# Column scores broadcast straight from the score weights, and four row blocks loaded behind the stores

**Profile.** How to read it: one execution, slowest core, us unless ns; L and a number is a source line. 1 busy time by engine, 2 the same in 40 slices (tenths; PEclk the granted TensorE clock), 3 DMA queues, 4 the chain that set the end, 5 groups by cost and what they waited for, 6 DMA issues and landing times.

```text
span 323.8 us, 6184 instructions
## 1 busy us (share of the span) xinstructions
PE 306.2 (95%) x2235; PEld 223.2 (69%) x2237; DVE 219.3 (68%) x326; ACT 185.4 (57%) x286; POOL 104.7 (32%) x111
## 2 busy tenths in 40 slices
PE   8999978773999998999999999999999999999996
PEld 4899965571633432566666666467777779999996
DVE  5779989950353469999999983799999887010101
ACT  1639987253621166999999951179999776000000
POOL 2010012237246567855888633435400000000000
PEclk9999999996999999999999999999999999999999
DMA  8999899999999757439989985100343366430112
GB/s 252 409 408 420 331 400 404 310 303 378 393 413 367 256 198 271 165 118 358 318 305 321 371 275 184 35 10 17 120 133 130 128 186 211 142 120 0 34 35 64
DMA packets 29611, 75.22 MB, mean 232 GB/s; under 512 B 6506, under 2 KB 13068, under 8 KB 28428
## 3 DMA queue, kind: packets, MB, share of 16 engines
q1 hardware_dynamic: 19588, 56.19, 47.7%
q0 software_dynamic: 9728, 18.37, 16.5%
q10 hardware_dynamic: 264, 0.26, 0.2%
HBM read 71.89 MB, written 19.15 MB: 281 GB/s over the span
## 4 chain that ended last, share of the span: by engine, by line
PE 87%; DMA 5%; DVE 4%; ACT 2%; issue 1%; DVEq 0%; POOLq 0%; ACTq 0%
PE ps L618 33%; PE ps L650 18%; PE ps L630 18%; PE ps L432 6%; PE ps L561 5%; DMA ring<-adj_t,slot_idx 2%; DMA adj_t<-den_now 2%; PE ps L449 2%; DVE big L1025 2%; ACT big L690 1%; PE ps L503 1%; PE ps L496 1%; PE ps L442 1%; PE ps L520 1%; PE ps L476 1%
## 5 line engine op out<-in xcount | busy, mean ns | idle before, releaser
L618 PE MATMUL ps<-ring,den_now 128*128 128x512 f32 x256 | 121.4, 606 | 8.1 <-DMA ring<-adj_t,slot_idx 6.2
L1025 DVE SCALAR_TENSOR_TENSOR big<-big,goes_on,ps 128x1024 f32 x64 | 81.7, 1277 | 45.1 <-PE ps L618 44.6
L394 POOL DMA_INDIRECT ring<-adj_t,slot_idx x64 | 76.6, 1197 | 71.1 <-PE ps L618 44.6
L618 PEld LDWEIGHTS ps<-ring,den_now 128*128 128x128 f32 x256 | 44.9, 192 | 55.4 <-issue 52.7
L630 PEld LDWEIGHTS ps<-table,big 128*128 128x128 f32 x512 | 61.7, 192 | 12.9 <-issue 12.7
L630 PE MATMUL ps<-table,big 128*128 128x128 f32 x512 | 62.2, 275 | 0.0
L650 PEld LDWEIGHTS ps<-row_bc,big 128*128 128x128 f32 x512 | 59.3, 192 | 2.9 <-issue 2.9
L650 PE MATMUL ps<-row_bc,big 128*128 128x128 f32 x512 | 60.6, 275 | 0.0
L768 ACT ACTIVATE den_now<-reg_w,slot_np,slot_gp 128x128 f32 x64 | 30.5, 487 | 27.9 <-PE ps L618 21.9
L782 ACT ACTIVATE reg_sq<-big 128x1024 f32<-128x1024 f32 x32 | 33.5, 1048 | 17.2 <-DVE big L1025 12.2
L1036 DVE SCALAR_TENSOR_TENSOR reg_n<-row_bc,w_inv,big 128x1024 f32<-128x1024 f32 x32 | 41.0, 1283 | 1.6
(11 more groups left out here) (185 smaller groups left out, 171.2 us busy)
## 6 DMA issues: line engine op xcount, KB each, us to landing
adj_t<-big SPq DMA_DIRECT2D x16, 1024.0 KB, 11.7
big<-adj_t SPq DMA_DIRECT2D x32, 512.0 KB, 4.8
big<-in_adj SPq DMA_DIRECT2D x12, 1024.0 KB, 13.7
ring<-in_adj SPq DMA_DIRECT2D x4, 1024.0 KB, 19.3
reg_w<-in_x SPq DMA_DIRECT2D x2, 512.0 KB, 4.6
ring<-adj_t,slot_idx POOLq DMA_INDIRECT x64, 5.5
xw_dram<-table SPq DMA_DIRECT2D x1, 1024.0 KB, 14.9
row_bc<-s_line_dram SPq DMA_DIRECT2D x1, 1024.0 KB, 17.7
```

The source lines that it names most:

```text
L394: nc.gpsimd.indirect_dma_start(out=half_slots[k], out_offset=None, in_=adj_t[h], in_offset=bass.IndirectOffsetOnAxis(ap=slot_idx[:, s:s + ...
L618: nc.tensor.matmul(ps[:, b + c, :], den_now[:, k, :], half_slots[k][:, c * CH:(c + 1) * CH], start=True, stop=True).then_inc(num_done, 1)
L1025: V.scalar_tensor_tensor(out=part, in0=part, scalar=goes_on[:, s:s + 1], in1=ps[:, b:b + HC, :].rearrange("p b n -> p (b n)"), op0=ALU.mul ...
```

**Timings so far.**

| | before |
|---|---|
| median of 3 runs | 325.13 us |
| profiled execution, its own time | 325.61 us |
| its span | 323.8 us |
| PE (TensorE matmul) busy | 306.2 us, 95% |
| DVE (VectorE) busy | 219.3 us, 68% |
| ACT (ScalarE) busy | 185.4 us, 57% |
| POOL (GpSimd) busy | 104.7 us, 32% |
| q1, the DMA queue of SyncE | 56.19 MB |
| q0, the gathers | 18.37 MB |

**Computes.**

```python
h = jnp.maximum(_layernorm(x, axis=-1), 0.0)
XW = jnp.matmul(h, W)
s_col = jnp.matmul(XW, a[0, :f])
s_row = jnp.matmul(XW, a[0, f:])
Z1 = jax.nn.leaky_relu(s_row[:, None] + s_col[None, :], negative_slope=0.01)
den = jnp.exp(Z1)
num = jnp.matmul(A, den)
att = jnp.where(num != 0, den / jnp.where(num != 0, num, 1.0), 0.0)
H = jnp.matmul(A, jnp.matmul(att, XW))
return x + H
```

**Change tried.**

- The norm now multiplies by the reciprocal deviation before the transposes (the ReLU of the first half moves behind its transpose). Column scores are made by four 512-wide matmuls whose weights are the column of `W a` broadcast over 128 columns, so each is at once the score line on all partitions; a copy and sixteen 1 x 128 transposes give the scores by node. The row scores are sixteen matmuls of one column.
- XW is computed later, in four groups between the turned row blocks, and copied out by ScalarE without a scale.
- Row blocks 12 to 15 are loaded as whole rows into `row_bc`, `table`, `reg_sq` and `row_bc` again, each at a later point of the program, and turned in steps 1, 4, 6 and 8. Row blocks 10 and 11 move to the places where there were idle matmuls and row block 13. The transposed features use free room in `big`.
- The carries of half 1 go to steps 9 to 15 and its stores to steps 10 to 24 (before: carries in steps 3 to 10, stores in steps 4 to 25).
- Two multiplications move from VectorE to GpSimd, and one copy from VectorE to ScalarE.

```diff
...
-    COUNTS_AFTER = {3: (0,), 4: (1,), 5: (2,), 6: (3,), 7: (4, 5), 8: (6,), 9: (7, 8), 10: (9, 10),
-                    11: (11, 12, 13, 14, 15)}
-    EXPS_AFTER = 9
+    COUNTS_AFTER = {3: (0, 1), 4: (2,), 5: (3,), 6: (4, 5), 7: (6, 7), 8: (8, 9, 10), 9: (11, 12, 13, 14, 15)}
+    EXPS_AFTER = 8
...
-    H1_TURN = {0: T - 2, 1: T - 1}
-    ROW_EXP_AT = 13
-    H1_CARRIES = {3 + k: (2 * k, 2 * k + 1) for k in range(T // 2)}
-    H1_CARRIES_AT = 11
+    H1_TURN = {1: T - 4, 4: T - 3, 6: T - 2, 8: T - 1}
+    ROW_EXP_AT = 14
+    H1_CARRIES = {9 + k: range(T * k // 7, T * (k + 1) // 7) for k in range(7)}
+    H1_CARRIES_AT = 16
...
+        late_rows = [row_bc[:, :], table.rearrange("p t f -> p (t f)"), reg_sq[:, :], row_bc[:, :]]
+        pick_row = row_bc[:, 0:N // 2].bitcast(BF16).rearrange("p (t r) -> p t r", r=P)
         w_bc = reg_w
-        h_t = reg_sq
+        h_t = big[:, :, H - P:H]
...
-                    sp.dma_start(big[:, :, r * P:(r + 1) * P], rows.rearrange("p (t k) -> p t k", k=P)).then_inc(
-                        ld_late[r % RING], 16)
+                    sp.dma_start(late_rows[r % RING], rows).then_inc(ld_late[r % RING], 16)
...
-            for r in range(T - RING, T):
-                load_row(r)
-
             sp.wait_ge(s_line_ok, 1)
             sp.dma_start(s_line_dram.rearrange("o (t p) -> (o t) p", p=P), s_line).then_inc(s_stored, 16)
 
             sp.wait_ge(w_line_ok, 1)
             sp.dma_start(w_line_dram.rearrange("o (t p) -> (o t) p", p=P), w_line).then_inc(w_stored, 16)
+            sp.wait_ge(xw_sb, C)
+            sp.dma_start(xw_dram.rearrange("(p t) f -> p t f", t=T), table[:, :, :]).then_inc(xw_stored, 16)
+            sp.wait_ge(pick_s_done, 1)
+            load_row(T - 4)
             sp.wait_ge(w_stored, 16)
             sp.wait_ge(node_done, 1)
             sp.dma_start(w_bc[:, N // 2:N], w_line_dram[:, N // 2:N].broadcast_to((P, N // 2))).then_inc(w_loaded, 16)
-            sp.wait_ge(xw_sb, XW_BANKS)
-            sp.dma_start(xw_dram.rearrange("(t p) f -> p t f", p=P), table[:, :, 0:FO]).then_inc(xw_stored, 16)
+            sp.wait_ge(xw_stored, 16)
+            load_row(T - 3)
+            sp.wait_ge(num_done, 1)
+            load_row(T - 2)
+            sp.wait_ge(adj_turned, (T - 3) * C)
+            load_row(T - 1)
             sp.wait_ge(s_stored, 16)
+            sp.wait_ge(adj_turned, T * C)
             sp.dma_start(row_bc[:, :], s_line_dram.broadcast_to((P, N))).then_inc(row_loaded, 16)
 
             sp.wait_ge(adj_sb, T * C)
             for k in range(PIECES):
-                sp.wait_ge(num_done, (3 * k + 4) * HC)
+                sp.wait_ge(num_done, (2 * k + 10) * HC)
...
+            pool.wait_ge(exps_ok, 2)
+            pool.wait_ge(member_ok, 1)
+            nc.gpsimd.tensor_tensor(carry_w[:, :, T:2 * T], member_ext[:, :, 0:T],
+                                    p_nat[:].unsqueeze(2).broadcast_to((P, T, T)), ALU.mult).then_inc(p_weights_ok, 1)
...
+            pool.wait_ge(pick_ok, 1)
+            nc.gpsimd.tensor_tensor(pick_node[:, :, 0:S], in_step, tile_skip[:].unsqueeze(2).broadcast_to((P, T, S)),
+                                    ALU.mult).then_inc(pick_tile_ok, 1)
...
+                    pool.wait_ge(adj_turned, (T - 2) * C)
...
-                    nc.tensor.matmul(ps[:, bank, :], zeros[:, 0:P], zeros[:], start=True, stop=True)
+                    nc.tensor.matmul(ps[:, bank, 0:2 * P], zeros[:, 0:P], zeros[:, 0:2 * P], start=True, stop=True)
...
+            for g, sem_sb, n in ((0, h_sb, 1), (2, act_h_sb, 1), (1, h_sb, 2), (3, act_h_sb, 2)):
+                pe.wait_ge(sem_sb, n)
+                nc.tensor.matmul(ps[:, g, :], w_aug[:, FO:FO + 1].broadcast_to((P, P)), h_t[:, g * G:(g + 1) * G, :],
+                                 start=True, stop=True).then_inc(col_done, 1)
+
+            for g, sem_sb, n in ((0, col_sb, 1), (2, act_col_sb, 1), (1, col_sb, 2), (3, act_col_sb, 2)):
+                pe.wait_ge(sem_sb, n)
+                for t in range(g * G, (g + 1) * G):
+                    last = nc.tensor.transpose(ps[:, 2 if g else 0, t:t + 1], col_bc[0:1, t * P:(t + 1) * P],
+                                               ident[0:1, 0:1])
+                last.then_inc(c_turned, 1)
+
             for t in range(T):
-                b = t // XW_B
-                if t % G == 0:
-                    if t < T // 2:
-                        pe.wait_ge(h_sb, t // G + 1)
-                    else:
-                        pe.wait_ge(act_h_sb, t // G - 1)
-                if b == 1 and t % XW_B == 0:
-                    pe.wait_ge(h_sb, 2)
-                if b == 2 and t % XW_B == 0:
-                    pe.wait_ge(act_h_sb, 1)
-                if b == 3 and t % XW_B == 0:
-                    pe.wait_ge(act_h_sb, 2)
-                if b >= C and t % XW_B == 0:
-
-                    pe.wait_ge(xw_sb, b - C + 1)
-                last = nc.tensor.matmul(ps[:, b % C, t % XW_B * FA:(t % XW_B + 1) * FA], h_t[:, t * P:(t + 1) * P],
-                                        w_aug, start=True, stop=True, skip_group_check=True)
-                if t % XW_B == XW_B - 1 or t == T - 1:
-                    last.then_inc(xw_done, 1)
+                last = nc.tensor.matmul(ps[:, 3, t:t + 1], h_t[:, t, :], w_aug[:, FO + 1:FO + 2], start=True, stop=True,
+                                        skip_group_check=True)
+            last.then_inc(s_done, 1)
+
+            def xw_group(g):
+
+                if g == 1:
+                    pe.wait_ge(nat_ok, 2)
+                if g == 2:
+                    pe.wait_ge(s_nat_ok, 1)
+                if g == 3:
+                    pe.wait_ge(xw_sb, 1)
+                for k in range(G):
+                    last = nc.tensor.matmul(ps[:, (1, 2, 3, 1)[g], k * P:(k + 1) * P], h_t[:, g * G + k, :],
+                                            w_aug[:, 0:FO], start=True, stop=True, skip_group_check=True)
+                last.then_inc(xw_done, 1)
...
-            for g in range(2):
-                turn_group(1, g)
-            pe.wait_ge(nat_ok, 1)
-            for c in range(C):
-                spread(c_nat, c, (c + 2) % C, col_done)
-            for g in range(2, C):
-                turn_group(1, g)
+            turn_adj(1)
+            xw_group(0)
+            xw_group(1)
             turn_adj(2)
+            xw_group(2)
+            xw_group(3)
...
-            for r in range(4, T - RING):
+            for r in range(4, T - 6):
                 turn_adj(r)
                 for t in COUNTS_AFTER[r]:
                     count_later(t)
 
 
-            keep_warm(2, 7)
+            keep_warm(2, 10)
+            pe.wait_ge(shift_ok, 2)
             pe.wait_ge(bound_in_ok, 1)
             nc.tensor.matmul(ps[:, 1, 0:T], ones[:], bound_in, start=True, stop=True).then_inc(bound_done, 1)
-            keep_warm(2, 8)
+            turn_adj(T - 6)
...
-            turn_adj(T - 4)
...
-            turn_adj(T - 3)
+            turn_adj(T - 5)
...
+            act.wait_ge(var_ok, T + 1)
+            nc.scalar.activation(std, mean_var[:, :, 1], ACT.Sqrt, bias=eps_col[:, 0:1]).then_inc(std_ok, 1)
             act.wait_ge(mean_ok, 1)
             for t in range(T // 2, T):
-                nc.scalar.activation(x_sb[:, t, :], x_sb[:, t, :], ACT.Relu,
-                                     bias=minus_mean[:, t:t + 1]).then_inc(act_norm_ok, 1)
-            act.wait_ge(var_ok, T + 1)
-            nc.scalar.activation(std, mean_var[:, :, 1], ACT.Sqrt, bias=eps_col[:, 0:1]).then_inc(std_ok, 1)
+                nc.scalar.activation(x_sb[:, t, :], x_sb[:, t, :], ACT.Relu, bias=minus_mean[:, t:t + 1],
+                                     scale=rstd[:, t:t + 1]).then_inc(act_norm_ok, 1)
+            copy_turned(0, 0, 1)
             for k, g in enumerate((2, 3)):
                 act.wait_ge(h_turned, 2 * k + 2)
-                nc.scalar.copy(h_t[:, g * CH:(g + 1) * CH], ps[:, g, :]).then_inc(act_h_sb, 1)
-            copy_turned(0)
-            act.wait_ge(xw_sb, XW_BANKS)
+                nc.scalar.copy(h_t[:, g * G:(g + 1) * G, :],
+                               ps[:, g, :].rearrange("p (k f) -> p k f", k=G)).then_inc(act_h_sb, 1)
+            for k, g in enumerate((2, 3)):
+                act.wait_ge(col_done, 2 * k + 2)
+                nc.scalar.copy(col_bc[:, g * CH:(g + 1) * CH], ps[:, g, :]).then_inc(act_col_sb, 1)
+            copy_turned(0, 1, C - 1)
+            act.wait_ge(s_done, 1)
+            nc.scalar.copy(s_nat[:], ps[:, 3, 0:T]).then_inc(s_nat_ok, 1)
             copy_turned(1)
-            act.wait_ge(tri_ok, 9)
+
+            def copy_xw(g):
+                act.wait_ge(xw_done, g + 1)
+                nc.scalar.copy(table[:, g * G:(g + 1) * G, :],
+                               ps[:, (1, 2, 3, 1)[g], :].rearrange("p (k f) -> p k f", k=G)).then_inc(xw_sb, 1)
+
+            copy_xw(0)
+            copy_xw(1)
+            act.wait_ge(tri_ok, 10)
             act.wait_ge(wa_done, 1)
```

(116 more changed lines are left out.)

11 lines of the change are left out of this document (4 added, 7 removed).

**Estimate beforehand.** Until step 0 a chain of small dependent work, and behind it a transfer, was taken as the bound, then mostly TensorE. 13 + 1 - 3.5 - 0.5 = 10 us gained gave 315 us, between 309.5 and 320 us.

**Outcome.** The edit cost 2.1% of the run time.

The kernel became slower: 332.44 us, the median of 4 runs (330.27 to 333.26), against 324.88 us (324.45 to 326.06). The ratio is 1.0212, with a 95% interval of 1.0164 to 1.0261; the two medians alone would give 1.0233. One more execution on record took 331.45 us. Not only the median moved: the changed kernel's runs lie 3.0 us apart, those of before 1.6 us. The profiled execution took 330.27 us with a span of 328.2 us, the lowest of the four, 4.4 us more than the span of before.

The account below looks back on a forecast made before the run.

Parts of the forecast that it names:

- the 13 us: Head of the kernel: slot weights near 62.5 us would let step 0 start near 64.5 us, 13 us gained.
- 4 us against: Between the steps: 3.5 us lost to two more turned row blocks, 0.5 us allowed for delayed rows and row scores.
- The comparisons would start 6 us sooner: Head, VectorE: with scores from wide matmuls, comparisons would start near 17.5 us instead of 23.40 us, 6 us sooner.
- The comparisons themselves would not change: Head, VectorE: the comparisons stay as they were, so their earlier start of 6 us carries on to the slot weights.
- The slot weights would be done near 62.5 us, with two multiplications on GpSimd: Before step 0: VectorE, 6 us sooner and relieved of two multiplications, finishes at about 62.5 us instead of 69.61 us.
- The clock: First step, 3.75 us against 1.72 us at the lower clock: less TensorE waiting returns 2 us at most, 1 counted.
- The carry store and the first gather would find the queue free: Before step 0: late rows go out after these transfers, which took 7.55 and 7.89 us, so slot weights decide.
- Step 0 sooner, so the end sooner by as much: From the first step on TensorE is mostly the bound, so the 13 us gained at step 0 count in full.
- Two more turns between the steps, 3.5 us: Between the steps, where TensorE has no room: two more row blocks turned at 1.75 us each, 3.5 us lost.
- The way in which it would end slower: Rows 12 to 15 and half-1 stores late, each turn stalling TensorE some 4 us: 15 us more, about 330 us; slower 0.07.

**Why the prediction was wrong.**

The forecast was 315 us, as the sum of 13 us for an earlier step 0, 1 us for the clock, and 4 us against; the kernel took 332.44 us against 324.88 us before (ratio 1.0212). The term that failed is the 13 us: step 0 started 0.4 us sooner. The main cause is in the head of the kernel, in TensorE's list. The new work of TensorE, sixteen one-column matmuls and four XW groups, stands there ahead of the counts and of the turning of row blocks, and VectorE stood 6.22 us in its comparisons for it; besides, the granted clock fell to half at the one-column matmuls. That took away the whole earlier start, so that nothing paid for the two more blocks turned between the steps. With these matmuls and groups moved behind the counts (the reordered kernel below) it took 327.14 us (ratio 1.0058), 5.3 us less, with the clock in the head at 1.00 as well. It was still slower than before the change: step 0 then came 6.25 us sooner, and two more turned blocks and transfers still to be done took that back.

- **The comparisons would start 6 us sooner.** Nearly right: 18.48 us instead of 23.40 us, 4.9 us sooner.
- **The comparisons themselves would not change.** This is the step that failed first. VectorE compares, TensorE counts, and VectorE may be four comparisons ahead at most. It stood 6.22 us until TensorE had worked off the row scores (3.74 us), four XW groups (3.9 us) and three turned blocks. The ranks came at 47.55 us instead of 47.41 us. I had costed the work that left VectorE's list and not what came into TensorE's. With the row-score matmuls widened, and the clock at 1.00, the wait was still 4.60 us; with the order changed it was gone, and the ranks came at 44.74 us.
- **The slot weights would be done near 62.5 us, with two multiplications on GpSimd.** They were done at 70.35 us instead of 69.61 us. The late ranks are the main part; and of the 0.98 us that left VectorE's list with one of these multiplications, two rows behind it took 0.95 us more. Even with the order changed the weights came at 67.59 us.
- **The clock.** I counted on 1 us given back. In the head the trace has TensorE busy without a gap, with one-column matmuls from 18.4 to 22.0 us, and then a granted clock of 0.50, the level of 1.2 GHz: a block's turn took 3.60 us instead of 1.9. Widening just these matmuls to 128 columns kept the clock at 1.00 there and took the kernel from 332.44 to 328.89 us (ratio 1.0212 to 1.0121), and its runs from 3.0 to 1.1 us apart. So the one-column form of these matmuls costs some 3 to 3.5 us of the 7.6 us by the medians, and about 2 us of the 5.3 us above are then left to the order, if the two add up. The mean granted clock of whole executions fits: 0.969 to 0.974 in the four of the changed kernel, 0.979 to 0.984 in the four with the wide form. But the profiled pair shows only 0.7 us of it at the first XW product (136.73 us against 137.42 us), so where the rest of the 3 to 3.5 us goes is not shown. The Trainium skill, page "TensorE: Matmul & The Clock Gate", section "What's actually happening", says that the low level is the default and that activity releases it, with the low state coming after idle time. The trace here shows the fall with a busy share of 1.00 in the stretches before it, so a full busy row is no proof that the higher clock will be granted. Later, with TensorE waiting for transfers, the first two steps took 6.86 us instead of 3.44 us, where only one step had suffered before: that fits the page.
- **The carry store and the first gather would find the queue free.** Wrong, and it made the 13 us. The carry rows' store took 6.73 us and the first gather 8.19 us, near the 7.55 us and 7.89 us before the change. The stores of half 0 were issued at 43.24 us instead of 37.08 us, because their last row block was turned later, and the transfers fell to 31 GB/s from 36 to 44 us, where they had been at 324 GB/s. The 2.3 MB not moved there (293 GB/s less for 8 us) had to go later, at some 410 GB/s. And the XW store and blocks 12 and 13 were still issued beside the first gathers. The Trainium skill, page "DMA: Bandwidth & Descriptors", section "Issuing engines are not separate DMA queues", says that transfers of all engines run on the same 16 DMA engines and interleave; the trace agrees, since GpSimd's first gather took 8.19 us with SyncE's bulk under way, and 6.97 us when blocks 12 and 13 were held back.
- **Step 0 sooner, so the end sooner by as much.** This is a second false step under the first. With the row scores and XW groups moved behind the counts step 0 started at 71.50 us, 6.25 us sooner than before the change, and the first XW product still came at 133.88 us against 133.46 us. Two more turns of 1.75 us took 3.5 us, and steps 1, 3 and 4 waited 4.8 us, steps 3 and 4 while the transfers ran at 406 to 428 GB/s. Two rearrangements of the transfers (half of the stores sent in the idle window, and blocks 12 and 13 loaded behind step 0) moved step 0 by 3.0 and 1.5 us, and the kernel took 331.12 and 332.06 us, neither to be told from the changed one. Taking 3 MB of late row blocks away from the reordered kernel took 4.7 us off. I read this as two limits close together up to about 90 us: the megabytes still to move, and the turns between the steps.
- **Two more turns between the steps, 3.5 us.** The size was right: each took 1.75 us in the chain of waits. What a turn costs at the end was not settled: with three quarters of two turns left out the kernel took 331.46 us, not to be told from 332.44 us, while the clock of its head was low for longer.
- **The way in which it would end slower.** I named row blocks that come late and stall each turn. In the changed kernel no turn waited for its block. A block did come late once its load was moved behind step 0: TensorE stood 2.62 us for it. The slowdown came from the head, which that sentence did not look at.

For the profiled pair the sum closes ahead of the first product: step 0 0.4 us sooner, two more turns 3.5 us, and low clock in the first steps about 1.1 us more than before (6.86 - 3.44 = 3.4 us against 3.75 - 1.72 = 2.0 us, and 0.3 us in a turn), which makes 4.2 us beside the 4.0 us measured. The other runs of the changed kernel are 2 to 3 us longer than the profiled one, and why is open. A longer low clock does not account for it: the executions of 330.27, 332.44 and 333.26 us all had a mean granted clock of 0.974.

**What to carry to other kernels.**

When work moves off one engine, write down the program order of the engine that receives it, up to the next thing that the first engine waits for: here the 4.9 us by which VectorE started sooner were lost to TensorE's list within 15 us. Where the transfers run full over a long stretch, count the megabytes that must have moved by a point and look for idle windows, since compute that starts sooner may then only wait for the same bytes: here a step 0 that came 6.25 us sooner brought no earlier first product. And a one-column float32 matmul is no cheap matmul: sixteen took 3.74 us, and 3.84 us with 128 columns, and the narrow form cost the clock.

**What the runs showed of the hardware.**

- 16 float32 matmuls with a full 128 x 128 weight took 3.74 us with one column and 3.84 us with 128 columns.
- With such one-column matmuls in one unbroken run the granted clock fell to 0.50 in all four profiled executions, although TensorE was busy all the time, and stayed there for 3.4 to 10 us; the stores behind it were issued at 43.0 to 46.4 us. In two of them it fell at the end of the run of matmuls, in the two others before it (that run then took 4.24 and 5.80 us instead of 3.74 us). In groups of four between turned blocks (1.03 us each) the clock stayed at 1.00. Sixteen one-element transposes stand just ahead of them; the run with widened matmuls kept these and the clock stayed at 1.00, so they alone do not do it.
- While GpSimd multiplied beside them, two rows of VectorE took longer than before. The multiplication L1008 (L973 before) took 1.24 us instead of 0.71 us, and L1009 (L974 before) 2.70 us instead of 2.28 us, which is 0.95 us together. No run puts the multiplications back, so the cause is argued. Not every overlap costs: in the kernel before, a multiplication of GpSimd (58.57 us, 1.06 us long) also lay beside L973.

```profile
58.64 1.24 DVE L1008 TENSOR_SCALAR reg_sq<-den_now,prow 128x512 bf16<-128x512 bf16 x1
59.80 2.70 DVE L1009 TENSOR_TENSOR row_bc<-reg_n,den_now 128x2048 bf16<-128x2048 f32 x1
```
```profile
59.08 0.71 DVE L973 TENSOR_SCALAR reg_sq<-den_now,prow 128x512 bf16<-128x512 bf16 x1
59.70 2.28 DVE L974 TENSOR_TENSOR row_bc<-reg_n,den_now 128x2048 bf16<-128x2048 f32 x1
```
```profile
58.69 1.05 POOL L378 TENSOR_TENSOR reg_sq<-den_now,tile_skip 128x512 bf16<-128x512 bf16 x1 [3.97 <-DVE den_now L1006]
...
60.32 2.66 POOL L383 TENSOR_TENSOR reg_w<-reg_n,iota_step 128x256 bf16<-128x256 f32 x1
```
